# Zero-point correction of the gate and up weights: from a rank-1 matmul to an in-place add on VectorE, with the cast before it in four pieces

### What is the reference?

```python
def _qlinear(x, wq, scale):                    # wq: int32, 0..255
    W = (wq.astype(jnp.float32) - 128.0) * scale[:, None]
    return jnp.einsum('bsd,hd->bsh', x, W)

x = _layernorm(x + attention(x))               # 16 heads, causal, width 2048
gate = _silu(_qlinear(x, wq_gate, s_gate))     # 2048 -> 5632
up = _qlinear(x, wq_up, s_up)                  # 2048 -> 5632
x = _layernorm(x + _qlinear(gate * up, wq_down, s_down))   # 5632 -> 2048
```

### What does the change do?

The rank-1 matmuls, the column sum and its copy to `rowb` are gone. In the first tile VectorE adds -128 to each gate and up buffer in place once it is loaded; the matmuls and the stores wait for that add, so the DRAM copies hold corrected weights. The cast of the normalised activations to bf16 is issued as four activations of 2048 columns instead of one of 8192, and every fourth matmul waits for its quarter. The first loads of down weights wait for the gate and up matmuls that last read those buffers, not for the last product `t_H[-1]`.

```diff
-                    t_co = sc.st(
-                        "s",
-                        lambda s: s.activation(C[:, :], dst_f32[:, :],
-                                               AF.Copy),
-                        deps=t_norm, inc="S")
+                    t_co = []
+                    for j in range(4):
+                        t_co.append(sc.st(
+                            "s",
+                            lambda s, j=j: s.activation(
+                                C[:, j * 2048:(j + 1) * 2048],
+                                dst_f32[:, j * 2048:(j + 1) * 2048],
+                                AF.Copy),
+                            deps=t_norm[4 * j:4 * j + 4], inc="S"))
...
-            for kc in range(NEC):
-                d = [t_y16, tok_pb["SM"]] if kc == 0 else []
-                t_cs = MM(SM[0:1, :], onesb[:, :],
-                          C[:, kc * 512:(kc + 1) * 512],
-                          kc == 0, kc == NEC - 1, d,
-                          inc="T" if kc == NEC - 1 else None)
-            t_cs_e = sc.st(
-                "s",
-                lambda s: s.activation(rowb[0:1, :], SM[0:1, :], AF.Copy),
-                deps=[t_cs, tok_rowb_free], inc="S")
-            tok_pb["SM"] = t_cs_e
...
                         deps=[t_u_free[gb]], inc=("Dp2", "Dst3")[gb])
+                    t_gl = sc.st(
+                        "v",
+                        lambda v, gb=gb: v.tensor_scalar(
+                            AR[:, AR_GS[gb]:AR_GS[gb] + 2048],
+                            AR[:, AR_GS[gb]:AR_GS[gb] + 2048],
+                            -128.0, None, ALU.add),
+                        deps=[t_gl], inc="V")
+                    t_ul = sc.st(
+                        "v",
+                        lambda v, gb=gb: v.tensor_scalar(
+                            AR[:, AR_US[gb]:AR_US[gb] + 2048],
+                            AR[:, AR_US[gb]:AR_US[gb] + 2048],
+                            -128.0, None, ALU.add),
+                        deps=[t_ul], inc="V")
                     st_g = sc.dma(
...
                 for dc in range(NEC):
-                    d = [t_gl, t_y16, tok_pb[gn]] if dc == 0 else []
-                    MM(pgb,
-                       AR[:, AR_GS[gb] + dc * 128:AR_GS[gb] + (dc + 1) * 128],
-                       C[:, dc * 512:(dc + 1) * 512],
-                       dc == 0, False, d)
-                t_gm = MM(pgb, m128b[0:1, :], rowb[0:1, :], False, True,
-                          [t_cs_e], inc="T")
+                    d = [t_gl, tok_pb[gn]] if dc == 0 else []
+                    if dc % 4 == 0:
+                        d = d + [t_y16s[dc // 4]]
+                    t_gm = MM(pgb,
+                              AR[:, AR_GS[gb] + dc * 128:AR_GS[gb] + (dc + 1) * 128],
+                              C[:, dc * 512:(dc + 1) * 512],
+                              dc == 0, dc == NEC - 1, d,
+                              inc="T" if dc == NEC - 1 else None)
...
+                gms.append(t_gm)
+                ums.append(t_um)
...
-            t_d_free = [t_H[-1], t_H[-1]]
+            t_d_free = [[gms[42], gms[43]], [gms[43], ums[42]]]
```

More of the change, by code:

```diff
@@ L242, in build_program @@
         tok_sc_rd = [None, None]
-        tok_rowb_free = None
         tok_expt_rd = [None, None]
@@ L737, in layernorm @@
                 if cast_out:
-                    t_co = sc.st(
-                        "s",
-                        lambda s: s.activation(C[:, :], dst_f32[:, :],
-                                               AF.Copy),
-                        deps=t_norm, inc="S")
+                    t_co = []
[7 more added lines that the diff above has]
+                            deps=t_norm[4 * j:4 * j + 4], inc="S"))
                 return t_norm, t_co, t_sq[-1], [t_bcm, t_bcr], t_st2
-            t_norm1, t_y16, t_sq1, rows_rd1, _ = layernorm(
+            t_norm1, t_y16s, t_sq1, rows_rd1, _ = layernorm(
                 B, A, t_w2, AR_H, [], cast_out=True)
             tok_rows_free = rows_rd1
-            tok_C_free = [t_y16]
-            for kc in range(NEC):
-                d = [t_y16, tok_pb["SM"]] if kc == 0 else []
-                t_cs = MM(SM[0:1, :], onesb[:, :],
-                          C[:, kc * 512:(kc + 1) * 512],
-                          kc == 0, kc == NEC - 1, d,
-                          inc="T" if kc == NEC - 1 else None)
-            t_cs_e = sc.st(
-                "s",
-                lambda s: s.activation(rowb[0:1, :], SM[0:1, :], AF.Copy),
-                deps=[t_cs, tok_rowb_free], inc="S")
-            tok_pb["SM"] = t_cs_e
+            tok_C_free = [t_y16s[-1]]
             t_g_free = [t_wo_free[0], t_wo_free[1]]
@@ L764, in build_program @@
             t_H = []
+            gms = []
+            ums = []
             def conv_wd(row):
@@ L861, in build_program @@
                 for dc in range(NEC):
-                    d = [t_gl, t_y16, tok_pb[gn]] if dc == 0 else []
-                    MM(pgb,
-                       AR[:, AR_GS[gb] + dc * 128:AR_GS[gb] + (dc + 1) * 128],
-                       C[:, dc * 512:(dc + 1) * 512],
-                       dc == 0, False, d)
-                t_gm = MM(pgb, m128b[0:1, :], rowb[0:1, :], False, True,
-                          [t_cs_e], inc="T")
+                    d = [t_gl, tok_pb[gn]] if dc == 0 else []
[6 more added lines that the diff above has]
+                              inc="T" if dc == NEC - 1 else None)
                 for dc in range(NEC):
                     d = [t_ul, tok_pb[un]] if dc == 0 else []
[L871 to L876, removed]
+                    if dc % 4 == 0:
+                        d = d + [t_y16s[dc // 4]]
+                    t_um = MM(pub,
+                              AR[:, AR_US[gb] + dc * 128:AR_US[gb] + (dc + 1) * 128],
+                              C[:, dc * 512:(dc + 1) * 512],
+                              dc == 0, dc == NEC - 1, d,
+                              inc="T" if dc == NEC - 1 else None)
+                gms.append(t_gm)
+                ums.append(t_um)
                 if ti == 0:
@@ L903, in build_program @@
                 t_H.append(t_hcv)
-            tok_rowb_free = t_um
-            t_d_free = [t_H[-1], t_H[-1]]
+            t_d_free = [[gms[42], gms[43]], [gms[43], ums[42]]]
             t_z = []
```

### What does the profiler show before the change?

How to read it: one execution, slowest core, us unless ns; L and a number is a source line. 1 busy time by engine, 2 the same in 40 slices (tenths; PEclk the granted TensorE clock), 3 DMA queues, 4 the chain that set the end, 5 groups by cost and what they waited for, 6 DMA issues and landing times.

```text
span 4433.2 us, 36104 instructions; the slowest of 8 cores (4408.3 to 4433.2 us)
## 1 busy us (share of the span) xinstructions
PE 3418.1 (77%) x13728; PEld 1255.9 (28%) x13728; DVE 801.3 (18%) x1187; ACT 846.4 (19%) x977; POOL 57.3 (1%) x100
## 2 busy tenths in 40 slices
PE   0278655656697678899995888799995888699996
PEld 0012222222242122344441223244341222244442
DVE  1132211100003322100014221210005221301002
ACT  1132100000002342100002443100002554200000
POOL 0000000000000000000000000000000000000000
PEclk9978878878897788899996889899996998899998
DMA  7501599999840202344432002244430100244343
GB/s 232 147 1 52 132 233 235 250 238 238 215 148 23 76 1 95 100 138 134 145 111 76 1 1 95 90 134 137 142 124 25 52 1 10 86 137 136 126 144 103
DMA packets 136519, 505.73 MB, mean 114 GB/s; under 512 B 13088, under 2 KB 21408, under 8 KB 129184
## 3 DMA queue, kind: packets, MB, share of 16 engines
q1 hardware_dynamic: 85216, 354.51, 25.0%
q0 software_dynamic: 20992, 54.53, 7.8%
q10 hardware_dynamic: 30144, 94.38, 6.0%
HBM read 463.52 MB, written 94.37 MB: 126 GB/s over the span
## 4 chain that ended last, share of the span: by engine, by line
PE 63%; DMA 18%; DVE 9%; ACT 5%; issue 3%; ACTq 0%; DVEq 0%; SPq 0%; POOL 0%; POOLq 0%
PE SA L163 18%; PE O L163 17%; PE SB L163 17%; PE SM L163 8%; DMA B<-wd 5%; DMA wd_b<-B 4%; PE KV L163 3%; DMA AR<-wu 2%; DVE A L720 2%; ACT AR L501 2%; DMA AR<-wo_b 1%; DMA B<-wo 1%; DMA wu_b<-AR 1%; DVE AR L296 1%; DMA AR<-wd_b 1%
## 5 line engine op out<-in xcount | busy, mean ns | idle before, releaser
L163 PE MATMUL O<-AR 128*128 128x512 bf16 x3456 | 838.6, 391 | 123.5 <-ACT AR L501 90.0
L163 PE MATMUL SA<-C,AR 128*128 128x512 bf16 x2816 | 674.1, 395 | 134.1 <-DMA AR<-wg 85.0
L163 PE MATMUL SB<-C,AR 128*128 128x512 bf16 x2816 | 668.5, 392 | 123.9 <-DMA AR<-wg 78.7
L163 PEld LDWEIGHTS O<-AR 128*128 128x128 bf16 x3456 | 335.3, 100 | 578.4 <-issue 230.6
L163 PEld LDWEIGHTS SA<-C,AR 128*128 128x128 bf16 x2816 | 270.0, 101 | 494.0 <-issue 223.9
L163 PEld LDWEIGHTS SB<-C,AR 128*128 128x128 bf16 x2816 | 268.5, 100 | 479.0 <-issue 206.0
L163 PE MATMUL SA<-AR 128*128 128x512 bf16 x832 | 251.2, 417 | 59.9 <-DVE AR L296 52.9
L163 PE MATMUL SM<-AR,onesb 128*1 128x512 bf16 x640 | 222.6, 434 | 60.9 <-DVE AR L567 60.9
L163 PE MATMUL SB<-AR 128*128 128x512 bf16 x832 | 232.2, 393 | 9.7 <-DMA AR<-wo_b 7.2
L501 ACT ACTIVATE AR<-SA 128x1024 bf16<-128x1024 f32 x160 | 164.0, 1025 | 393.8 <-PE SA L163 317.1
L296 DVE CAST AR<-KV 128x512 bf16<-128x512 f32 x160 | 110.7, 692 | 465.8 <-PE KV L163 465.8
(11 more groups left out here) (93 smaller groups left out, 1887.4 us busy)
## 6 DMA issues: line engine op xcount, KB each, us to landing
AR<-wd_b SPq DMA_DIRECT2D x128, 704.0 KB, 4.2
AR<-wg_b SPq DMA_DIRECT2D x132, 512.0 KB, 3.3
AR<-wu_b SPq DMA_DIRECT2D x132, 512.0 KB, 3.3
AR<-wo_b SPq DMA_DIRECT2D x64, 512.0 KB, 3.5
B<-wd SPq DMA_DIRECT2D x32, 1024.0 KB, 10.0
AR<-wg POOLq DMA_DIRECT2D x44, 512.0 KB, 11.6
AR<-wu POOLq DMA_DIRECT2D x44, 512.0 KB, 13.6
wg_b<-AR ACTq DMA_DIRECT2D x44, 512.0 KB, 10.7
```

What stands on the lines that cost most here:

```text
L163: t.matmul(o, l, r, start=a, stop=b),
```

### How fast was the old version?

| what | value |
|---|---|
| time before, median of 3 runs | 4563.08 us (4437.25 to 4668.21) |
| time of the profiled execution | 4434.75 us |
| its span, slowest core | 4433.2 us (all cores: 4408.3 to 4433.2) |
| TensorE matmul busy | 3418.1 us (77%), 13728 matmuls |
| VectorE busy | 801.3 us (18%) |
| ScalarE busy | 846.4 us (19%) |
| DMA traffic | 505.73 MB, mean 114 GB/s |
| mean granted TensorE clock, slowest core | 0.885 of full speed |

### What happened to the run time?

Change in run time: -1.7%.

The changed kernel took 4363.92 us (median of 10 runs), the kernel before 4440.55 us (10 runs); the ratio is 0.983, with a 95% interval of 0.982 to 0.985. The profiled execution after took 4357.95 us with a span of 4356.4 us, 76.8 us less than the 4433.2 us before.

A forecast was written before the change was run, and what follows sets the result against it. TensorE was taken to limit gate/up in tiles two to four, DMA the first tile. Gains of 60, 41 and 15 us (116) less 35 us in the first tile gave 81 us: 4435 to about 4350 us, range 4275 to 4480.

The forecast's parts named there:

- The matmuls that are dropped: Gate/up stage, tiles two to four, TensorE the limit: 264 fewer matmuls at 0.228 us each, 60 us less.
- The start of the stage: Gate/up start, later tiles: 5.3 us cast hidden, 5.65 us column sum gone, 2.7 us early matmuls; 41 us over three.
- The earlier load of the down weights: First down-projection loads wait for the last chunks' gate/up matmuls, not the last product: 5 us a tile, 15 us in three.
- fewer matmuls bring nothing: First tile: DMA engines 97% busy and TensorE only 64%, so dropping matmuls there gains nothing.
- the cost of the corrections: First tile: corrections stand behind wd conversion on VectorE; 44 chunks at 2.5 us, a third not absorbed, 35 us lost.
- The strongest way to the other side: First tile: each of 16 wd conversions leaves one load round exposed, 16 x 13 us or 208 us, giving 4527 us.

### Why was the prediction right in its sum and wrong in two terms?

The kernel became 1.7% faster, 4440.55 to 4363.92 us. The main cause is that the 264 one-row matmuls of the three later tiles are gone, 109 us; with 37 us at the start of the gate/up stages and 9 us in the down-projection these tiles gained 155 us. The first tile's gate/up lost 72 us of it, because each chunk's correction on VectorE stands behind the conversion of `wd` and TensorE waits for it. Forecast was 4350 us in a range of 4275 to 4480, from 116 us gained and 35 us lost. That the sum came out near is luck: two mis-sized terms nearly cancelled, the gain from the matmuls being put 49 us too small (60 against 109) and the first tile's loss 37 us too small (35 against 72). The largest chance, 0.45, was on a gain over 2%; the measured 1.7% had 0.42.

**The matmuls that are dropped: right place, price too low by half.** The forecast divided 7.75 us by 34 matmuls and took 0.228 us for each of 264, so 60 us. That average spreads the price of the odd two over all 34. A chunk took 7.753 us with them and 6.907 us without, so (7.753 - 6.907) / 2 = 0.42 us for each, and 0.216 us for the others. Over the 43 chunk intervals of three tiles it is 109 us. With a one-row matmul of zeros put back alone, the chunk took 7.753 us again; with a 128-row matmul of zeros in its place, 7.338 us. The one-row shape is what costs the second 0.2 us. The rows to see it in were in the trace before: a weight load of one row with 0.42 us of idle time ahead of it, starting with its matmul (1902.31 and 1902.32 us), where 128-row loads of the kernels without it start 0.2 us ahead. The Trainium skill ("TensorE: Matmul & The Clock Gate", section "Back-to-back issue gap") puts an isolated matmul of 512 columns at full clock at N/2.4 + 2.5 ns, about 216 ns, and one in a stream of weight loads and matmuls at about 131 ns. These chunks are such a stream, and the traces agree with the first figure and not with the second: 6.907/32 and 7.338/34 are both 0.216 us, and the measurement decides.

**The start of the stage: right steps, one cost left out.** Forecast were 13.6 us a tile from the hidden cast, the missing column sum and the early matmuls. The time to the first product fell by 12.9, 11.1 and 12.6 us, 37 us in three tiles against 41. The forecast took out the column sum's whole 5.65 us, of which 2.2 us came from running at first at a granted clock of 0.50 after idle time (16 x 0.216 is 3.46). That slow start did not go away but fell to the gate matmuls: the first 20 behind the last quarter of the cast took 6.14, 7.42 and 5.98 us in the three tiles where 20 x 0.216 is 4.32, 6.6 us more. The first chunk's two one-row matmuls give 0.85 us a tile back, and 40.9 - 6.6 + 2.5 = 36.8 us is what was measured.

**The earlier load of the down weights: right in kind, 15 us forecast, 9 measured on the slowest cores, 15 by the medians of the eight.** The last gate/up product to the first eviction of the down stage fell by 5.0, 5.4 and 6.3 us on the slowest cores, as forecast. In the second and third tile the other 15 evictions then took 4.3 and 3.0 us longer there (1.6 and 1.2 by the medians), so part was given back.

**The first tile: "fewer matmuls bring nothing" was wrong.** With the corrections left out its stage took 678.4 us against 705.2 before (671.5 against 694.6 by the medians). This is 27 us less: 13.0 us before the first product, and 13.8 us in the chunks. A reason that fits, but was not tested apart, is that the loads of `wg` and `wu` waited 81 us for matmuls even in the kernel before, while the DMA engines were 90% busy over the stage.

**The first tile: the cost of the corrections was put at 35 us and is 99.** The forecast named the right cause, VectorE's order, and took a third of 110 us without a reason for the third. The step that failed was the claim that only one product and two corrections, 2 to 3 us a chunk, are new, "in a loop whose idle share of DMA is small". New was also that TensorE could no longer run one chunk ahead. VectorE executes in order; a chunk's correction stood behind the wait for the third part of a `wd` row (23 us in one instance of the trace after), so the matmuls of that chunk, its products, and the loads that wait for those matmuls stood with it. The forecast read VectorE's waits ahead of these conversions as 262 us; with 211 us put down to the stores of converted rows they were 473 us. The high DMA share was taken as a cushion, but it rested on TensorE and the conversion running side by side: over the stage it fell from 90% to 79%. With each correction cut to 8 of its 2048 columns, the stage still took 751.1 us of 777.6, so 73 of the 99 us are order and waits and 26 are the work of 88 adds (80 and 22 of 102 us by the medians of the eight cores). With the full corrections issued inside the conversion's wait, it took 718.0 us (median 696.4) and the kernel 4294 us. The Trainium skill ("TensorE: Matmul & The Clock Gate", section "Architectural detail: the array is 16× 32×32, not 1× 128×128") says that ScalarE and VectorE take their instructions strictly first in, first out. The trace agrees: the correction at 863.88 us starts directly behind the product, with no wait of its own for its weights, after 23 us in which VectorE did nothing.

**The strongest way to the other side** was one exposed load round for each of 16 conversions, 208 us, because VectorE would wait for a chunk's weights before it could begin the next conversion. The measured cost is about half, 99 us, and came another way: ahead of the 88 corrections VectorE idled only 2.2 us for loads. It was TensorE that waited, behind the conversion, and the loads that waited for its matmuls (273 us for those of `wg`, 69 before). TensorE's waits for the corrections add up to 425 us, but the stage grew by 72: before, TensorE had waited too, 164 us of it for the loads of `wg`.

What stays open: on the slowest cores 40 of the 99 us remain even with the corrections inside the conversion's wait (718.0 against 678.4), and 26 us may be their work. The other 14 are mostly the choice of the core: in that kernel two cores took 718.0 and 716.1 us and the other six 687.5 to 696.9. By the medians 25 us remain (696.4 against 671.5), and the work is 22. Why two cores took 20 us longer wasn't looked into. That the order costs does not mean that any other order helps: with the corrections moved one chunk earlier but ahead of the conversion nothing came back (788.0 us, median 771.2), since the conversion then stood behind the wait for the chunk's load. How much of the first tile's loss comes from each of the two ties, of matmuls to the conversion and of loads to matmuls, wasn't measured.

### What carries over to other kernels?

Before a wait is put on an engine with idle time, list what stands ahead of it in that engine's program order and what those instructions wait for: here a 0.68 us add cost 99 us over 88 uses, most of it because it stood behind a load of another stream. Moving it ahead of that stream's conversion gave nothing back; in the gap between the conversion's parts it gave back 60 us (77 by the medians of the cores). And price an odd-shaped instruction by what the loop takes with and without it, not by the average of the loop.

### What did the runs show of the hardware?

A matmul with one contraction row costs 0.42 us at full clock among 128-row matmuls of the same 512 columns, which take 0.216 us. Its own weight load takes 0.09 us, hardly less than the 0.10 us of 128 rows; but neither it nor the next load begins ahead of its matmul, where 128-row loads begin 0.21 us ahead, under the matmul before. A 2048-column bf16 add in place on VectorE takes 0.68 us, and 0.16 us for 8 columns. After TensorE had idled, its first matmuls were granted half the clock (0.50), also behind three bursts of four matmuls: 20 of them took 5.98 to 7.42 us where 20 at 1.00 take 4.32 us.
